# Where the keys' mask of one attention phase is added, and two groups of unread matmuls

**Trace summary.** How to read it: one execution, slowest core, us unless ns; L and a number is a source line. 1 busy time by engine, 2 the same in 40 slices (tenths; PEclk the granted TensorE clock), 3 DMA queues, 4 the chain that set the end, 5 groups by cost and what they waited for, 6 DMA issues and landing times.

```text
span 2368.0 us, 60969 instructions
## 1 busy us (share of the span) xinstructions
PE 2020.8 (85%) x25792; PEld 1219.2 (51%) x25792; DVE 1304.9 (55%) x3229; ACT 967.7 (41%) x1580; POOL 429.9 (18%) x134
## 2 busy tenths in 40 slices
PE   4987988699899878654986999999999999999996
PEld 2335743345434334351333676666666666666665
DVE  5553144533433355414446766776766777677763
ACT  0332424222122212220333656556656656655653
POOL 0000000000000000022004333333332342342340
PEclk9897987789999978666897999999999999999998
DMA  8000100000000010021010000000000000000000
GB/s 237 1 1 27 38 7 1 19 19 28 10 1 1 1 36 1 1 81 27 18 43 2 2 29 22 3 29 19 5 29 12 13 29 12 13 29 12 12 2 11
DMA packets 45058, 52.21 MB, mean 22 GB/s; under 512 B 5248, under 2 KB 38992, under 8 KB 43776
## 3 DMA queue, kind: packets, MB, share of 16 engines
q1 hardware_dynamic: 43776, 46.32, 6.5%
q0 software_dynamic: 1024, 2.10, 0.3%
HBM read 44.67 MB, written 3.74 MB: 20 GB/s over the span
## 4 chain that ended last, share of the span: by engine, by line
PE 59%; DVE 19%; ACT 9%; issue 9%; POOL 1%; SPq 1%; DMA 0%; POOLq 0%; DVEq 0%; ACTq 0%
PE double L1666 4%; PE mixed L821 4%; PE single L1446 4%; ACT arena L1153 4%; PE double L711 4%; PE single L679 4%; PE double L1487 3%; PE double L728 3%; PE mixed L847 3%; PE mixed L1514 3%; PE single L1442 2%; PE double L1484 2%; DVE arena L962 2%; PE double L1482 2%; DVE arena L958 2%
## 5 line engine op out<-in xcount | busy, mean ns | idle before, releaser
L1235 POOL TENSOR_TENSOR arena<-arena 128x2048 f32<-128x2048 f32 x48 | 217.8, 4538 | 587.8 <-DVE arena L958 587.8
L1889 DVE TENSOR_REDUCE mx<-single 128x2 f32<-128x512 f32 (+1 forms) x320 | 207.9, 664 | 171.1 <-PE single L1446 168.7
L2179 ACT ACTIVATE arena<-double 128x1024 f32<-128x1024 f32 (+1 forms) x160 | 148.6, 983 | 306.4 <-PE double L1495 306.4
L679 PE MATMUL single<-arena 128*128 128x512 f32 x384 | 212.5, 637 | 9.7 <-issue 6.0
L1248 POOL DMA_INDIRECT slots_in<-arena x16 | 15.5, 972 | 1016.1 <-DVEq L2036 1011.6
L1153 ACT ACTIVATE arena<-double 32x1024 f32<-32x1024 f32 x192 | 194.6, 1014 | 4.6 <-PE double L773 0.8
L1239 POOL TENSOR_TENSOR arena<-arena 128x2048 f32<-128x2048 f32 x48 | 172.8, 3621 | 76.1 <-DVEq L969 76.1
L957 DVE TENSOR_TENSOR arena<-single,arena 128x512 f32<-128x512 f32 x192 | 132.1, 688 | 98.4 <-ACT arena L1123 96.4
L1446 PE MATMUL single<-arena 32*128 32x256 bf16 (+1 forms) x640 | 136.2, 300 | 9.5 <-DVE mx L1889 4.5
L958 DVE TENSOR_TENSOR arena<-single,arena 128x512 f32<-128x512 f32 x192 | 130.7, 681 | 0.0
L1123 ACT ACTIVATE arena<-single 128x512 f32<-128x512 f32 x192 | 115.1, 600 | 32.6 <-PE single L679 30.5
(11 more groups left out here) (291 smaller groups left out, 3601.6 us busy)
## 6 DMA issues: line engine op xcount, KB each, us to landing
arena<-in_w SPq DMA_DIRECT2D x32, 256.0 KB, 3.1
arena<-relb_line SPq DMA_DIRECT2D x2, 3072.0 KB, 21.5
arena<-in_l_wqkv SPq DMA_DIRECT2D x6, 1024.0 KB, 5.0
arena<-in_l_wqkv SPq DMA_DIRECT2D x6, 512.0 KB, 3.4
arena<-in_l_wo SPq DMA_DIRECT2D x6, 512.0 KB, 3.9
arena<-in_w SPq DMA_DIRECT2D x16, 176.0 KB
arena<-in_l_w SPq DMA_DIRECT2D x6, 384.0 KB, 2.9
arena<-in_cb SPq DMA_DIRECT2D x1, 2016.0 KB
```

What stands on the lines that cost most here:

```text
L679: mm(bank[k % 2], xsT[:, j * P:j * P + P], wqk[:, 512 * c:512 * c + 512], start=True, stop=True).then_inc(pj_psum, 1)
L1235: gp.tensor_tensor(t1[:, j, :], t1[:, j, :], t2[:, j, :], ALU.add).then_inc(pool_step, 1)
L1889: v.tensor_reduce(mx[:, qt, 2 * hp:2 * hp + 2], bank[i % 2].rearrange("p (h k) -> p h k", h=2)[:, :, seen_keys(p, qt)], AX.X, ALU.max).the ...
```

**Old kernel.**

| what | value |
|---|---|
| median of three runs | 2371.98 us |
| the profiled execution, its own time | 2370.18 us |
| its span in the trace | 2368.0 us |
| TensorE matmul busy | 2020.8 us (85%) |
| VectorE busy | 1304.9 us (55%) |
| ScalarE busy | 967.7 us (41%) |
| GpSimd busy | 429.9 us (18%) |
| mean granted TensorE clock | 0.919 |

**Computes.**

```python
def _L2_xattn_ref(src, dst, mask, Wq, Wk, Wv, Wo, rel_bias):
    ...
    scores = jnp.einsum('bqhd,bkhd->bhqk', q, k)
    ...
    bias = rel_bias[:, rp_bucket]
    scores = scores + bias[None]
    scores = jnp.where(mask, scores, -1000000000.0)
    attn = jax.nn.softmax(scores, axis=-1)
    out = jnp.einsum('bhqk,bkhd->bqhd', attn, v).reshape(B, T_q, H * D_K)
    return out @ Wo.T
```

```python
    _, sel = jax.lax.top_k(scores + expert_bias, TOP_K)      # second block
    ...
    _, top_inds = jax.lax.top_k(gates, TOPK)                 # third block
    pos = jnp.cumsum(mask.astype(jnp.int32), axis=0) * mask - 1
    keep = (pos < capacity) & mask
    ...
    exp_in = jnp.zeros((E, capacity, d), flat.dtype).at[e_flat, p_eff].set(flat[t_flat], mode='drop')
    hmid = jax.nn.gelu(jnp.einsum('ecd,edf->ecf', exp_in, W1) + b1[:, None, :], approximate=False)
```

**Patch.** The mask of the keys in the third attention phase (A2) is no longer added by a matmul in `scores`. The first key-row column of each mask tile is kept in a new tile `kcol`, and goes as the per-partition bias into ScalarE's exponential. The row maxima still see their own mask matmul. Besides, `keep_busy`, a function that was there before and issues matmuls whose result nobody reads, is called at two new places: 48 times before the first slots are turned in the third experts phase, and 16 times before the wait on VectorE's choice in the second.

```diff
+        kcol = carve([P, B, TB])
...
             def keep_busy(matmuls):
                 for _ in range(matmuls):
                     mm(bank[2], identb, g("c_causal"), start=True, stop=True)
...
-                masked = p in MASKS or p == A2
+                masked = p in MASKS
...
-                        elif p in MASKS:
+                        elif p in MASKS and p != A2:
                             mm(tiles[k], identb, MT[:, MASKS[p], b:b + 1, kt, :].broadcast_to([P, 2, S]), start=True, stop=False, skip_group_check=True)
                         if p == A2:
-                            mm(tiles[k], f("c_flip"), BT[:, h:h + 2, P - P * kt:P - P * kt + S], start=False, stop=False, skip_group_check=True)
+                            mm(tiles[k], f("c_flip"), BT[:, h:h + 2, P - P * kt:P - P * kt + S], start=True, stop=False, skip_group_check=True)
...
+                keep_busy(48)
                 turn_slots(0)
...
+                if m == 1:
+                    keep_busy(16)
                 pe.wait_ge(w_ready, ONE + m + 1)
...
             for n in range(12):
+                if n // 4 == MASKS[A2]:
+                    dve.wait_ge(mt_psum, ONE + n + 1)
+                    issue(v.tensor_copy(kcol[:, n % 4, :], Mb[n % 2][:, 0:2 * S].rearrange("p (t q) -> p t q", t=TB)[:, :, 0]))
                 dve.wait_ge(mt_psum, ONE + n + 1)
...
-                       ACT.Exp, scale=SCALE[p]).then_inc(p_ready, 1)
+                       ACT.Exp, scale=SCALE[p], **(dict(bias=kcol[:, b, s % 2:s % 2 + 1]) if p == A2 else {})).then_inc(p_ready, 1)
```

More of the change, by code:

```diff
@@ L1417, in prepare, with keep_busy @@
                 last.then_inc(v_psum, 1)
+            def keep_busy(matmuls):
+                for _ in range(matmuls):
+                    mm(bank[2], identb, g("c_causal"), start=True, stop=True)
             def turn_pairs(b):
@@ L1544, in project_outputs @@
                     last.then_inc(y_psum, 1)
-            def keep_busy(matmuls):
-                for _ in range(matmuls):
-                    mm(bank[2], identb, g("c_causal"), start=True, stop=True)
             def attention(p):
```

**Forecast.** The prediction took TensorE to bound the third attention phase. Its terms summed as 2372 - 14 (masks) - 1.5 (16 unread matmuls) - 1 (48 unread matmuls) + 0.5 (copies) = 2356 us, range 2345 to 2364 us.

**Outcome.** Faster: a run takes 0.67% less time than it did.

The kernel after takes 2352.82 us, the median of five runs (2348.18 to 2355.87); the kernel before takes 2371.54 us, the median of five (2365.57 to 2374.54). The ratio is 0.9933, with a 95% interval of 0.9911 to 0.9955: 18.7 us less by the medians. The profiled execution of after took 2350.10 us and has a span of 2347.9 us, 20.1 us less than before's span.

What follows compares the result with a forecast made beforehand.

Steps and rivals of the forecast that it cites:

- 64 x 0.22 = 14 us: Third attention: removing 64 mask matmuls, each said to occupy the array for 0.22 us on the path, saves 14 us.
- The bias operand: Third attention: the exponential's new bias operand costs it nothing; 1.7 us of bias matmuls still cover about 1 us per half step.
- At most 0.5 us: At the start of the kernel: VectorE's four small copies cost at most 0.5 us.
- 1.5 us: Second experts phase: 16 unread matmuls raise the clock for share and hidden matmuls; up to 3.8 us possible, 1.5 counted.
- 1 us: Third experts phase: if 48 unread matmuls keep the clock, 16 hidden matmuls save about 2.3 us; 1 counted.
- The case for "slower": Third attention: gaps without masks drop the clock to 0.5 for some 50 us, costing 25 us, giving 2383 us; slower 0.04.

**Why the prediction was right, and where it missed.**

The prediction said 2356 us, in a range of 2345 to 2364; the kernel took 2352.82 us. Its main claim held: in the third attention phase TensorE sets the pace, so mask matmuls taken off it shorten the phase. This is the main cause of the measured 18.7 us: 10.9 of them by the traces, 11.6 by the time of a kernel with nothing else changed. The phase fell from 201.50 to 190.62 us, and to 190.57 us in the kernel with only the mask moved, which took 2359.05 us against 2370.62, a ratio of 0.9951 (0.9932 to 0.9970). That the total came within 3.5 us owes something to luck, for all three terms of the saving were missed, two too large and one too small, and about 5 us of the measured gain belong to no term.

Term by term:

- **"64 x 0.22 = 14 us" for the mask matmuls: right in kind, too large.** They gave 10.9 us, 0.17 us each. A half step with two masks and the four instructions of two bias matmuls took 2.16 us and takes 1.82 without the masks. The step that failed was to take the time from a matmul's start to the next one's start as what its removal gives. Without the mask the first float32 bias instruction takes 0.53 us, where its neighbours take 0.43; that 0.10 us comes back in 24 of the 25 unbroken runs of bias matmuls and brings 14 us down to about 11.5. In the last run the clock was low, 0.72 over 6 us, which cost 1.6 us there, and the wait behind it gave about half of that back. That the 0.10 us is the float32 weight load (0.19 us, the mask's bfloat16 load took 0.10), now behind short matmuls that don't cover it, fits most of the rows but was not tried by itself; the one run without it, 0.43 from the first on, follows 128x128 float32 matmuls.
- **The bias operand was expected to cost the exponential nothing: not so for ScalarE, nearly so for the time.** The exponential went from 1021 to 1110 ns. ScalarE still waited 98.1 us for TensorE in the phase, and TensorE's waits for it at the start of half steps rose from 0.2 to 0.5 us in sum.
- **"At most 0.5 us" for VectorE's copies at the start:** 0.64 us of work, and no cost seen. The four copies took 0.16 us each, between 37.5 and 39.4 us, and no engine is seen to wait for them. The way to the second experts phase took 457.4 us before, 460.2 after, and 455.6 us in another kernel that has the copies too.
- **"1.5 us" for the 16 unread matmuls in the second experts phase: too small.** They gave 2.7 us, in each of the four kernels that have them (178.87 to 178.90 us for the phase, against 181.56 and 181.47 without). The prediction had seen up to 3.8 us in the share matmuls and the hidden matmuls behind them, and cut it for idle gaps. The share matmuls went from 3.75 to 1.95 us, and the transposes ahead of them, which it hadn't counted, from 1.88 to 1.05; but the clock fell again behind them, and the first hidden matmuls stayed slow.
- **"1 us" for the 48 in the third experts phase: nothing came there.** The prediction doubted that the clock would last from their end to the slots' arrival, and it didn't. The 48 ended 6.1 us before the slots arrived, and the granted clock was back at 0.50; the 16 hidden matmuls took 5.80 us, and 5.90 in the kernel before. With 74 in place of 48 the gap was 0.52 us, the clock stayed at 1.00 and they took 3.69 us. The Trainium skill ("TensorE: Matmul & The Clock Gate", What's actually happening) has the array throttled by default and released by activity; both traces agree with that.

These terms sum to 13.6 us, which would give 2371.5 - 13.6 = 2358 us and a ratio of 0.9943, inside the measured interval of 0.9911 to 0.9955. The last 5 us of the median are not assigned to any part of the change. The kernel with only the mask moved gained 11.6 us and the one with only the unread matmuls 2.8, together 14.4, or a ratio of 0.9939, which the interval allows as well. In the profiled pair 6.5 us of 20.1 fell in stages that the change doesn't touch: the fifth attention took 142.8 us before and 137.7 after, with a clock that differed (windows view, before and then after, the first 81 and 79 us of that phase, with 466 matmul records in both):

```profile
1105.00:1186.00 81.00, 75.25 (x466) 28.40 (x466) 41.78 (x82) 24.74 (x40) 0.00 (x0) 0.84 0.06 24
```
```profile
1094.40:1173.00 78.60, 72.42 (x466) 28.14 (x466) 41.45 (x80) 24.72 (x40) 0.00 (x0) 0.88 0.05 16
```

Two readings of this rest are left open. One is scatter: 30 runs of the same kernel before differ by 20 us from the fastest to the slowest, and stages without any change differ by up to 9.5 us between traces. The other is that the unread matmuls of the third experts phase act on the stages behind it. With the change whole but for these 48, 12 runs gave 2362.91 us, 10 us above the kernel after, though the third experts phase took the same time; 11 of the 12 were slower than the slowest of the kernel after's five. Behind that phase the three traces with such matmuls took 1253 to 1259 us and the three without 1259 to 1270. Against it speaks that the unread matmuls alone, 16 and 48, gave 2.8 us in 12 runs, no more than the 16 account for, and that the clock is low ahead of the fifth attention with and without the 48 (0.52 and 0.54 over 30 us of idle TensorE). Each kernel has one trace, so neither reading is shown.

The case for "slower", a clock falling to 0.5 for 50 us of the third attention, came only in small: the window from 640 to 820 us has 0.96, before it had 0.98, and the low stretch was part of the last score step. A kernel that keeps the mask matmuls and has only the unread ones added showed the same fall in that step, so it isn't owed to the missing masks.

**What to carry to other kernels.**

Where TensorE sets the pace and ScalarE waits for it, an additive term that is the same for every column of a partition, as this mask over keys is for every query, is better placed in the activation's bias operand than in an accumulating matmul: here it cost ScalarE 0.09 us per tile of 1024 columns and saved TensorE 0.17 us per matmul of 512. Count a removed matmul by the length of the whole step, with what it leaves behind: the next one may take longer without it. Matmuls that only keep the clock up should run until just before the real work; here the group that ended 6 us early gave nothing in its phase, and the one that ended 0.52 us early gave 1.8 us. A change of under 1% in a kernel whose clock switches often is judged by stage lengths and by whole times together: the stages say where the time went, and where the two disagree by several us, as here, part of the effect stays unexplained.

**What the runs showed of the hardware.**

- A float32 matmul instruction of 512 columns behind short 32-row bfloat16 matmuls took 0.53 us from its start to the next one's, and 0.43 in a row of its like; behind a bfloat16 matmul of 512 columns it showed no such extra.
- An exponential over 128 x 1024 took 1021 ns without and 1110 ns with a per-partition bias.
- The granted clock rose while TensorE ran the unread matmuls and was at 0.50 again after 6.1 us of idleness; with 0.52 us of idleness it stayed at 1.00. A stretch of 3.8 us with 1.04 us of work in it was followed by half the clock as well.
- Stages that no part of the change touches differed from trace to trace with the same instructions in them: the fifth attention by 7.5 us (137.7 to 145.2), the fourth block by 9.5 us (1115.8 to 1125.3).
